# The weights' product of the aggregations in three f16 parts, and own rows counted in the matrix itself

## The chip, the cores and the metric

The program runs on one core of a Trainium2 chip. The metric is the device time of one execution in microseconds (us). TensorE does the matrix products, VectorE and ScalarE the work on rows, SyncE (SP) and GpSimd (POOL) issue transfers.

## The reference

Four graph layers over one graph of 3125 nodes, 256 features and 50000 edges follow one another, each with a residual and a normalisation. Two of them aggregate over the edges by a sum:

```
# three GCN convolutions (self-loops are added to the edges)
h = h @ W.T
msg = h[row] * (dinv[row] * dinv[col])[:, None]
out = segment_sum(msg, col) + b          # relu behind the first two

# gin: edges carry features e
e = relu(ea @ ee_w1 + ee_b1) @ ee_w2 + ee_b2
agg = segment_sum(x[src] + e, dst)
h = (1 + eps) * x + agg                  # then an MLP of three layers
```

The other two layers are attentions over the same edges; the change does not touch them.

## The kernel before, in words

The kernel first builds, block by block, a dense matrix of edge counts (3125 x 3125, f16) in DRAM, together with the sums of the edge features. A node block has P = 125 rows; there are NB = 25 blocks. `stage_aggregate` runs four times: g1, g2 and g3 for the three GCN convolutions (about 787 to 961, 961 to 1138 and 1138 to 1311 us) and gi for gin (about 1726 to 1901 us). In the profile the tiles of the first three are called g_..., those of the last gi_....

For each block, SyncE loads the block's columns of the count matrix into one of five slots of `a_ring` (`Ring.load`). TensorE multiplies the slot with `parts`, which holds the node rows as two f16 parts side by side, 2 x 256 columns: 25 products into one PSUM bank (line 829), and a 26th with the identity that adds the block's own row for the self-loop (line 831). ScalarE takes the low half out of PSUM (line 864, tile z_lo) and VectorE adds the high half to it (line 896, tile z). TensorE turns z with two transposes (line 840; in gin it turns er, the block's edge rows), ScalarE copies the turned block out (line 869, tile zt), TensorE multiplies it with the layer's 256 x 256 weights in f32 (line 848; each such product shows as two in the profile), and VectorE finishes the rows (line 911 and following; in gin 902 to 909).

This runs as a pipeline over blocks. In the step of block s each engine does part 0 of block s, part 1 of block s-1 and part 2 of block s-2, in that order: TensorE the 26 products of s, the transposes of s-1, the weights' product of s-2. The first five steps are written out; the other twenty are a loop of four rounds of five on every engine. Each engine runs its own program in order, and semaphores tie them: `s_agg` (products done), `s_zlo`, `s_z`, `s_tr` (turned), `s_zt`, `s_y` (weights' product done), `s_post` (finish has read it).

Two things stand in VectorE's program between steps. In g2 the argument `then` makes VectorE fold the weights of three later projections (`Projection.fold`) after the fifth step. In gin, behind two steps of every five, it computes the low f16 part of a piece of the MLP's weights (`low_weights`, line 929). `Own` holds a stage's weights and bias and loads them ahead of time.

Of the kernel before, what the change touches and what calls it, by code (L numbers as in the profile page):

```python
# [12 lines left out]
F32 = mybir.dt.float32  # L13
# [9 lines left out]
P = 125  # L23
# [7 lines left out]
GB = 5  # L31
# [626 lines left out]

class Own:


    def __init__(self, nc, ctx, name, w, bias, rb1=None, eps=None):
# [11 lines left out]
        self.s_w = sem(f"{name}_own")  # L674

    def load(self, sp):
        for tile, src in zip(self.into, self.src):
            sp.dma_start(tile[:], src).then_inc(self.s_w, 16)


class Projection:
# [71 lines left out]
def stage_aggregate(nc, k, name, ring, last_pass, parts, finish, own, out_parts=None, mw=None, then=()):  # L753
# [6 lines left out]
    with ExitStack() as ctx:  # L760
# [3 lines left out]
        a_ring = ring.tile  # L764
        before = ring.passes * NG * 16
        ring.passes += 1
        wt, brow, s_w, nw = own.wt, own.brow, own.s_w, own.many
        for projection in then:
            projection.scratch(nc, ctx)
        z_lo = sb("z_lo", [P, GB, D], F32)  # L770
        z = sb("z", [P, GB, D], F32)
        zt = sb("zt", [128, GB, 2, P], F32)
        t = sb("t", [P, D], F32)
        g = sb("g", [P, D], F32)
        s_agg, s_zlo, s_z, s_tr, s_zt, s_y, s_post = (sem(x) for x in (
            "agg", "zlo", "z", "tr", "zt", "y", "post"))
        ps_t = k.ps[:, 6, 0:2 * P].rearrange("p (h n) -> p h n", h=2)
        ps_y = k.ps[0:P, 7, 0:D]
        if gin:
# [6 lines left out]
        with nc.Block() as block:  # L786
# [32 lines left out]

            @block.tensor  # L820
            def _(pe):
                pe.wait_ge(s_w, 16 * nw)

                def step(s, i, it=None):
                    if at(s, 0):
                        pe.wait_ge(ring.loaded[i], before + 16 if it is None else it * 16 + (before + 16))
                        bank = BANK3[i]
                        for c in range(NB):
                            pe.matmul(k.ps[0:P, bank, :], a_ring[0:P, i, c * P:(c + 1) * P], parts[:, c, :],  # L829
                                      start=(c == 0), stop=False)  # L830
                        pe.matmul(k.ps[0:P, bank, :], k.ident16[:], blk(parts, s), start=False,  # L831
                                  stop=True).then_inc(s_agg, 1)
                    if at(s, 1):
                        j = slot(s, 1, i)
                        pe.wait_ge(s_z, s)
                        if not isinstance(s, int) or s >= 2:
                            pe.wait_ge(s_zt, s - 1)
                        src = er if gin else z
                        for h in range(2):
                            tr = pe.transpose(ps_t[:, h, :], src[:, j, h * 128:(h + 1) * 128], k.ident[0:P, 0:P])  # L840
                        tr.then_inc(s_tr, 1)
                    if at(s, 2):
                        j = slot(s, 2, i)
                        pe.wait_ge(s_zt, s - 1)
                        if not isinstance(s, int) or s >= 3:
                            pe.wait_ge(s_post, s - 2)
                        for h in range(2):
                            mm = pe.matmul(ps_y, zt[:, j, h, :], wt[:, h, :], start=(h == 0), stop=(h == 1))
                        mm.then_inc(s_y, 1)

                for i in range(GB):
                    step(i, i)
                with pe.Fori(1, NG) as it:
                    for i in range(GB):
                        step(it * GB + i, i, it)
                for i in range(2):
                    step(NB + i, i)

            @block.scalar
            def _(act):  # L860
                def step(s, i, it=0):
                    if at(s, 0):
                        act.wait_ge(s_agg, s + 1)
                        act.mul(z_lo[:, i, :], k.ps[0:P, BANK3[i], D:2 * D], 1.0 / LO).then_inc(s_zlo, 1)  # L864
# [16 lines left out]

            @block.vector
            def _(dve):
                dve.wait_ge(s_w, 16 * nw)
                if gin:
                    dve.tensor_scalar(rb1row[:], rb1row[:], 0.0, None, ALU.max)
                    dve.tensor_scalar(eps1[:], eps1[:], 1.0, None, ALU.add)
                    dve.drain()

                def step(s, i, it=None):  # L890
                    if at(s, 0):
                        if gin:
# [3 lines left out]
                        dve.tensor_tensor(z[:, i, :], k.ps[0:P, BANK3[i], 0:D], z_lo[:, i, :],  # L896
                                          ALU.add).then_inc(s_z, 1)
                    if at(s, 2):
                        b = s - 2
                        dve.wait_ge(s_y, s - 1)  # L900
                        if gin:
                            dve.scalar_tensor_tensor(t[:], blk(k.xs, b), eps1[:, 0:1], z[:, slot(s, 2, i), :],
                                                     ALU.mult, ALU.add)
                            dve.scalar_tensor_tensor(g[:], brow[:], col(k.deg1, b), ps_y, ALU.mult,
                                                     ALU.add).then_inc(s_post, 1)
                            dve.drain()
                            dve.tensor_tensor(blk(k.y, b), t[:], g[:], ALU.add)
# [3 lines left out]
                        dve.scalar_tensor_tensor(t[:], ps_y, col(k.dinv, b), brow[:], ALU.mult,  # L911
                                                 ALU.add).then_inc(s_post, 1)
                        dve.drain()
                        if finish == "gcn":
# [10 lines left out]
                def low_weights(i, it=0):  # L925
# [3 lines left out]
                    dve.scalar_tensor_tensor(blk(mw.lo, it * 2 + q), staged[:, q], mw.SCALE, blk(mw.hi, it * 2 + q), ALU.mult,  # L929
                                             ALU.subtract).then_inc(mw.s_lo, 1)  # L930

                for i in range(GB):
                    step(i, i)
                    if gin and i in (1, 3):
                        low_weights(i)
                for projection in then:
                    projection.fold(dve)
                with dve.Fori(1, NG) as it:
                    for i in range(GB):
                        step(it * GB + i, i, it)  # L940
                        if gin and i in (1, 3):
# [997 lines left out]
```

## Time and profile before

| what | value |
|---|---|
| time, median of 3 runs (lowest, highest) | 3235.17 us (3234.8, 3235.48) |
| the profiled execution's time | 3236.36 us |
| its span | 3234.7 us |
| granted TensorE clock, mean over the span | 0.952 |
| TensorE busy | 2821.1 us (87%) |
| VectorE busy | 2264.9 us (70%) |
| ScalarE busy | 1419.5 us (44%) |

A busy share is a mean over stages that have different limits, so what the change is worth is read from the four aggregations, some 700 us of the span. The granted clock is a share of full speed, 2.4 GHz; the other level is half of it. Products are pipelined, so the time from one product's start to the next one's is shorter than the duration of one.

### The profile page before, as it was taken

What the parts mean: (1) busy time and instruction counts of PE and PEld (TensorE: products, weight loads), DVE (VectorE), ACT (ScalarE), POOL (GpSimd) and SP (SyncE); (2) the same over time, 40 slices, a digit from 0 to 9 for tenths busy, and PEclk for the clock granted to TensorE, in tenths of its full rate; (3) what the DMA queues carried; (4) which work ended last, traced back from release to release, by engine and by line L of the source; (5) the groups of instructions that cost most, each with busy time, mean ns of one, the idle gap of its engine ahead of it and who ended that gap; (6) DMA issues with size and microseconds to landing.
All of it is one profiled execution on the core that took longest, in us unless ns stands there. A gap on an engine that the chain in (4) does not pass through costs nothing. (4 is left out here: it accounts for less than half of the span.)

```text
span 3234.7 us, 51863 instructions
## 1 busy us (share of the span) xinstructions
PE 2821.1 (87%) x13972; PEld 1940.0 (60%) x13973; DVE 2264.9 (70%) x4982; ACT 1419.5 (44%) x2839; POOL 79.4 (2%) x118
## 2 busy tenths in 40 slices
PE   4999999985999999688896979999977989878884
PEld 2544444442666666477784646676745777667673
DVE  5899999994223222789974447777758889588994
ACT  1455555552000100365552125666645566355552
POOL 0000010110000000000000001000000000000000
PEclk8999999997999999899998989999988999989997
DMA  2122333444333332433205521000033431333311
GB/s 69 51 91 91 112 122 120 130 150 147 120 113 128 121 111 94 150 113 117 90 26 171 170 68 20 0 0 0 0 107 106 127 110 50 124 116 110 99 50 40
DMA packets 195993, 302.02 MB, mean 93 GB/s; under 512 B 32997, under 2 KB 173332, under 8 KB 195892
## 3 DMA queue, kind: packets, MB, share of 16 engines
q1 hardware_dynamic: 184164, 254.31, 25.3%
q0 software_dynamic: 11728, 46.45, 4.0%
q8 instruction: 53, 0.87, 0.1%
q14 instruction: 48, 0.39, 0.0%
HBM read 252.71 MB, written 47.98 MB: 93 GB/s over the span
## 5 line engine op out<-in xcount | busy, mean ns | idle before, releaser
L1403 PE MATMUL ps<-h_att,t_p 125*125 125x257 f32 x3750 | 862.8, 389 | 93.5 <-DVE t_p L1357 63.4
L1403 PEld LDWEIGHTS ps<-h_att,t_p 125*125 125x125 f32 x3750 | 703.4, 191 | 245.4 <-DVE t_p L1357 105.3
L1261 ACT ACTIVATE t_e<-t_rrow,q 125x625 f32<-125x625 f32 x375 | 303.6, 810 | 282.7 <-DVE t_p L1357 279.7
L1357 DVE SCALAR_TENSOR_TENSOR t_p<-t_e,m_counts 125x625 f32<-125x625 f32 x375 | 299.1, 805 | 33.5 <-PE ps L1403 22.5
L1346 DVE TENSOR_TENSOR t_e<-t_e 125x1250 f32<-125x1250 f32 (+1 forms) x195 | 273.9, 1405 | 59.5 <-ACT t_e L1263 57.8
L829 PE MATMUL ps<-parts_a,a_ring 125*125 125x512 f16 x1250 | 281.1, 382 | 39.4 <-PEq L600 37.1
L1263 ACT ACTIVATE t_e<-t_rrow,q_slope 125x625 f32<-125x625 f32 x375 | 300.2, 801 | 0.0
L487 ACT ACTIVATE r_e<-ps 125x512 f32<-125x512 f32 x254 | 152.0, 598 | 325.7 <-PE ps L530 325.7
L425 DVE TENSOR_SCALAR marks<-t_iota,begin,key 125x1050 f16<-125x1050 uint16 x508 | 279.9, 551 | 0.1
L547 PE MATMUL ps<-r_e,dst_hot 125*42 125x257 f32 x1016 | 274.2, 392 | 0.0
L541 PE MATMUL ps<-marks,low_hot 125*128 125x504 f16 x1524 | 273.7, 314 | 0.0
L829 PEld LDWEIGHTS ps<-parts_a,a_ring 125*125 125x125 f16 x1250 | 171.7, 138 | 138.7 <-issue 43.1
L896 DVE TENSOR_TENSOR g_z<-ps,g_z_lo 125x256 f32<-125x256 f32 x75 | 31.8, 425 | 314.8 <-ACT g_z_lo L864 314.1
L1289 DVE SCALAR_TENSOR_TENSOR m_qmax<-m_masks,q,m_qmax 125x625 f32<-125x625 bf16 x288 | 249.3, 866 | 4.0 <-DVE m_qmax L1289 0.5
L864 ACT ACTIVATE g_z_lo<-ps 125x256 f32<-125x256 f32 x75 | 28.7, 383 | 468.7 <-PE ps L831 468.7
L529 PE MATMUL ps<-w_hi_e,f_hilo 128*125 128x256 f16 x508 | 132.7, 286 | 77.5 <-DVE f_hilo L402 72.9
L541 PEld LDWEIGHTS ps<-marks,low_hot 125*128 125x128 f16 x1524 | 131.0, 98 | 97.4 <-issue 3.2
L529 PEld LDWEIGHTS ps<-w_hi_e,f_hilo 128*125 128x125 f16 x508 | 69.4, 137 | 191.8 <-issue 148.4
L424 DVE TENSOR_SCALAR low_hot<-lo_iota,low 125x128 f16<-125x128 f16 x508 | 129.1, 254 | 60.1 <-PE ps L541 38.2
L547 PEld LDWEIGHTS ps<-r_e,dst_hot 125*42 125x42 f32 x1016 | 100.7, 119 | 110.4 <-issue 61.5
L1551 PE MATMUL ps<-mw_hi,m_ut_hi 128*125 128x512 f16 x400 | 154.7, 387 | 13.1 <-ACT m_ut_hi L1631 12.9
L829 PE MATMUL ps<-parts_c,a_ring 125*125 125x512 f16 x625 | 142.1, 385 | 26.0 <-PEq L1120 26.0
(247 smaller groups left out, 4108.7 us busy)
## 6 DMA issues: line engine op xcount, KB each, us to landing
a_ring<-a_dram SPq DMA_DIRECT2D x100, 781.2 KB, 4.3
m_masks<-m_dram SPq DMA_DIRECT2D x75, 781.2 KB, 5.9
m_counts<-a_dram SPq DMA_DIRECT2D x75, 781.2 KB, 4.5
ea<-in_eaT SPq DMA_DIRECT2D x255, 125.0 KB, 2.1
a_dram<-a_out POOLq DMA_DIRECT2D x25, 781.2 KB, 3.9
m_dram<-m_out POOLq DMA_DIRECT2D x25, 781.2 KB, 3.9
gi_staged<-in_L_gnn_w SPq DMA_DIRECT2D x10, 512.0 KB, 5.9
xs<-in_x POOLq DMA_DIRECT2D x1, 3125.0 KB, 35.2
```

Of the source, the lines that this page charges most:

```text
L425: dve.tensor_scalar(marks[:, i], k.t_iota[:].rearrange("p c w -> p (c w)"), begin, key[:, tile[i]], ALU.add, ALU.is_equal).then_inc(s_mark ...
L529: pe.matmul(mlp[:, i], f_hilo[:, i, :], w_hi[:], start=True, stop=False, skip_group_check=True)
L541: mm = pe.matmul(k.ps[:, 3 * h + m, 0:(end - c) * W], low_hot[:, i, :], marks[:, i, c * W:end * W], start=(first and i == 0 and m < 2), st ...
L547: mm = pe.matmul(esum(h), dst_hot[:, i, :], r[:, i, :], start=False, stop=False, skip_group_check=True)
L829: pe.matmul(k.ps[0:P, bank, :], a_ring[0:P, i, c * P:(c + 1) * P], parts[:, c, :], start=(c == 0), stop=False)
L1261: act.activation(e[:, m, 0, c % 2, :], rrow[:, 0].rearrange("p j n -> p (j n)"), ACT.Exp, bias=k.q[:, c:c + 1])
L1263: act.activation(e[:, m, 1, c % 2, :], rrow[:, 1].rearrange("p j n -> p (j n)"), ACT.Exp, bias=k.q_slope[:, c:c + 1]).then_inc(s_e, 1)
L1289: dve.scalar_tensor_tensor(qmax[:], chunk(masks, c), k.q[:, c:c + 1], qmax[:], ALU.add, ALU.max).then_inc(s_max, 1)
L1346: dve.tensor_tensor(x, x, e[:, m, 1, 0:many, :], ALU.max).then_inc(s_x, 1)
L1357: dve.scalar_tensor_tensor(p[:, p_slot(g, c)], e[:, m, 0, c % 2, :].rearrange("p (j n) -> p j n", j=GB), 1.0, chunk(counts, c), ALU.min, A ...
L1403: mm = pe.matmul(k.ps[0:P, j, 0:D + 1], p[:, p_slot(g, c), j, :], k.h[:, c, :], start=(c == 0), stop=(c == NB - 1))
L1551: pe.matmul(ps_m[1][:, n, :], ut_hi[:, 0, c, :], part_w[:, c, n * 512:(n + 1) * 512], start=(c == 0 and part_w is w2_hi), stop=False, skip ...
```

## The change

- The weights' product: VectorE splits the f32 weights, times 64, into a high and a low f16 part at the start of a stage (`Own.split`). For each block VectorE finds the largest magnitude of every row (`top`), ScalarE scales the row by 256 over it (a new instruction, `up`), TensorE turns it, ScalarE writes the high f16 part, VectorE the low one (`zt_lo`), and TensorE makes three f16 products for each half: high by high, high by low, low by high. VectorE's finish takes the scales out again (`down`).
- The identity product goes. VectorE adds the identity to the block's own 125 columns of the count matrix in the ring (`loops`), in the step before the block's products; TensorE waits for that (`s_loop`) in place of the load.
- VectorE's loop over the last twenty steps is written out.

The diff, cut to its core:

```diff
 class Own:
+    def split(self, dve):
+        dve.wait_ge(self.s_w, 16 * self.many)
+        dve.tensor_scalar(self.w_hi[:], self.wt[:], self.SCALE, None, ALU.mult)
+        dve.drain()
+        dve.scalar_tensor_tensor(self.w_lo[:], self.wt[:], self.SCALE, self.w_hi[:], ALU.mult, ALU.subtract)
+        dve.drain().then_inc(self.s_split, 1)
...
             def _(pe):
-                pe.wait_ge(s_w, 16 * nw)
+                pe.wait_ge(own.s_split, 1)
...
-                        pe.wait_ge(ring.loaded[i], before + 16 if it is None else it * 16 + (before + 16))
+                        pe.wait_ge(s_loop, s + 1)
...
-                        pe.matmul(k.ps[0:P, bank, :], k.ident16[:], blk(parts, s), start=False,
-                                  stop=True).then_inc(s_agg, 1)
+                        mm.then_inc(s_agg, 1)
...
+                        pe.wait_ge(s_zs, s)
...
                         for h in range(2):
-                            mm = pe.matmul(ps_y, zt[:, j, h, :], wt[:, h, :], start=(h == 0), stop=(h == 1))
+                            for part_z, part_w in ((zt_hi, own.w_hi), (zt_hi, own.w_lo), (zt_lo, own.w_hi)):
+                                mm = pe.matmul(ps_y, part_z[:, j, h, :], part_w[:, h, :],
...
             def _(act):
...
+                    if at(s, 0):
+                        act.wait_ge(s_top, s + 1)
+                        rows = er if gin else z
+                        act.activation(rows[:, i, :], rows[:, i, :], ACT.Copy, scale=up[:, i:i + 1]).then_inc(s_zs, 1)
                     if at(s, 1):
                         act.wait_ge(s_tr, s)
...
-                        act.copy(zt[:, slot(s, 1, i)], ps_t).then_inc(s_zt, 1)
+                        act.copy(zt_hi[:, slot(s, 1, i)], ps_t).then_inc(s_zhi, 1)
...
             def _(dve):
-                dve.wait_ge(s_w, 16 * nw)
+                own.split(dve)
...
+                def loops(s, i, it):
+                    dve.wait_ge(ring.loaded[i], it * 16 + (before + 16))
+                    own_block = a_ring[0:P, i, s * P:(s + 1) * P]
+                    dve.tensor_tensor(own_block, own_block, k.ident16[:], ALU.add).then_inc(s_loop, 1)
+
+                def top(i, rows):
+                    dve.drain()
+                    dve.tensor_reduce(zmax[:, i:i + 1], rows, AX.X, ALU.max, apply_absolute_value=True)
+                    dve.drain()
+                    dve.tensor_scalar(zmax[:, i:i + 1], zmax[:, i:i + 1], 1e-30, None, ALU.max)
+                    dve.drain()
+                    dve.reciprocal(up[:, i:i + 1], zmax[:, i:i + 1])
+                    dve.drain()
+                    dve.tensor_scalar(up[:, i:i + 1], up[:, i:i + 1], own.TOP, None, ALU.mult).then_inc(s_top, 1)
...
                     if at(s, 0):
+                        if s + 1 < NB:
+                            loops(s + 1, (i + 1) % GB, (s + 1) // GB)
...
+                        top(i, er[:, i, :] if gin else z[:, i, :])
+                    if at(s, 1):
...
+                        dve.wait_ge(s_zhi, s)
+                        dve.tensor_tensor(zt_lo[:, j], ps_t, zt_hi[:, j], ALU.subtract).then_inc(s_ztlo, 1)
...
+                loops(0, 0, 0)
                 for i in range(GB):
                     step(i, i)
...
                 for projection in then:
                     projection.fold(dve)
-                with dve.Fori(1, NG) as it:
+                for it in range(1, NG):
```

Three places show how instructions move. Names: L-numbers are lines of the kernel at hand; ISA and REGISTER_ALU are register work of a loop.

TensorE, one step of the loop in g2, before:

```order
L829 MATMUL ps<-parts_b,a_ring 125x512 x25
L831 ISA
L831 MATMUL ps<-parts_b,ident 125x512
L840 MATMUL ps<-ident,g_z 128x125 x2
L848 MATMUL ps<-g_w,g_zt 125x256 x2
```

The same step of the change:

```order
L845 MATMUL ps<-parts_b,a_ring 125x512 x25
L856 MATMUL ps<-ident,g_z 128x125 x2
L866 MATMUL ps<-g_w_hi,g_zt_hi 125x256
L866 MATMUL ps<-g_w_lo,g_zt_hi 125x256
L866 MATMUL ps<-g_w_hi,g_zt_lo 125x256
L866 MATMUL ps<-g_w_hi,g_zt_hi 125x256
L866 MATMUL ps<-g_w_lo,g_zt_hi 125x256
L866 MATMUL ps<-g_w_hi,g_zt_lo 125x256
```

The identity product is gone, and six products with f16 parts stand where two with f32 operands stood.

VectorE in g2, from the end of the fold (its last reduction and memset) into the sixth step, before:

```order
L719 TENSOR_REDUCE p_w<-p_prod 128x2 x2
L721 MEMSET p_base 125x2
L938 UNCONDITIONAL_BRANCH
L938 ISA
L896 TENSOR_TENSOR g_z<-ps,g_z_lo 125x256
L900 REGISTER_ALU
L911 ISA
L911 SCALAR_TENSOR_TENSOR g_t<-ps,dinv,g_bias 125x256
L915 REGISTER_ALU
L915 TENSOR_SCALAR g_g<-g_t,dinv_lo 125x256
```

The same place of the change:

```order
L731 TENSOR_REDUCE p_w<-p_prod 128x2 x2
L733 MEMSET p_base 125x2
L918 TENSOR_TENSOR a_ring<-a_ring,ident 125x125
L939 TENSOR_TENSOR g_z<-ps,g_z_lo 125x256
L923 TENSOR_REDUCE g_zmax<-g_z 125x1
L925 TENSOR_SCALAR g_zmax<-g_zmax 125x1
L927 RECIPROCAL g_up<-g_zmax 125x1
L929 TENSOR_SCALAR g_up<-g_up 125x1
L946 TENSOR_TENSOR g_zt_lo<-ps,g_zt_hi 128x250
L961 SCALAR_TENSOR_TENSOR g_down<-g_zmax,dinv 125x1
L965 SCALAR_TENSOR_TENSOR g_t<-ps,g_down,g_bias 125x256
L969 TENSOR_SCALAR g_g<-g_t,dinv_lo 125x256
```

The addition to the ring (L918), which block 6 of TensorE needs, now stands behind the fold and in front of block 5's z; the register work between VectorE's instructions is gone.

VectorE in gin, one step of the loop with its piece of the MLP's weights, before:

```order
L894 TENSOR_TENSOR gi_er<-gi_e_in,gi_rb 125x256
L895 REGISTER_ALU
L896 TENSOR_TENSOR gi_z<-ps,gi_z_lo 125x256
L902 ISA
L902 SCALAR_TENSOR_TENSOR gi_t<-xs,gi_eps,gi_z 125x256
L904 ISA
L904 SCALAR_TENSOR_TENSOR gi_g<-gi_bias,deg,ps 125x256
L907 REGISTER_ALU
L907 TENSOR_TENSOR y<-gi_t,gi_g 125x256
L909 REGISTER_ALU
L909 TENSOR_REDUCE mw_ymax<-y 125x1
```

Such a step of the change, from the maximum of the edge rows on:

```order
L923 TENSOR_REDUCE gi_zmax<-gi_er 125x1
L925 TENSOR_SCALAR gi_zmax<-gi_zmax 125x1
L927 RECIPROCAL gi_up<-gi_zmax 125x1
L929 TENSOR_SCALAR gi_up<-gi_up 125x1
L946 TENSOR_TENSOR gi_zt_lo<-ps,gi_zt_hi 128x250
L950 TENSOR_SCALAR gi_down<-gi_zmax 125x1
L951 SCALAR_TENSOR_TENSOR gi_t<-xs,gi_eps,gi_z 125x256
L953 SCALAR_TENSOR_TENSOR gi_g<-gi_bias,deg,gi_t 125x256
L956 SCALAR_TENSOR_TENSOR y<-ps,gi_down,gi_g 125x256
L959 TENSOR_REDUCE mw_ymax<-y 125x1
L983 SCALAR_TENSOR_TENSOR mw_lo<-gi_staged,mw_hi 128x1024
L918 TENSOR_TENSOR a_ring<-a_ring,ident 125x125
```

Six instructions stand between z and gi_t that did not, one of them behind ScalarE's work, and the addition to the ring follows the MLP's piece.

## Rows read from the trace of the kernel before

**Rows 1.** Windows view, two aggregations: us, PE, PEld, DVE, ACT, POOL busy, clock, DMA

```profile
786.00:961.00 175.00, 170.35 (x800) 112.56 (x800) 49.94 (x126) 16.42 (x50) 0.00 (x0) 0.98 0.34 116
...
1725.00:1901.00 176.00, 171.07 (x800) 112.85 (x800) 74.42 (x164) 26.06 (x61) 0.10 (x1) 0.98 0.43 139
```

**Rows 2.** Timeline, one block of the first aggregation: start, us, instruction, idle before

```profile
945.69 0.38 PE L831 MATMUL ps<-parts_a,ident 125*125 x1
...
946.10 0.38 ACT L864 ACTIVATE g_z_lo<-ps 125x256 f32<-125x256 f32 x1 [6.04 <-PE ps L831]
...
946.12 1.03 PE L848 MATMUL ps<-g_w,g_zt 128*125 128x256 f32 x4
...
946.98 5.56 PE L829 MATMUL ps<-parts_a,a_ring 125*125 125x512 f16 x25
...
947.96 0.35 DVE L915 TENSOR_SCALAR g_g<-g_t,dinv_lo 125x256 f32<-125x256 f32 x1 [0.18 <-issue]
...
952.38 0.38 PE L831 MATMUL ps<-parts_a,ident 125*125 x1
```

**Rows 3.** Timeline, TensorE, the MLP's third layer in f16 parts

```profile
1979.77 0.27 PE L1567 MATMUL ps<-m_w_hi,m_ut_hi 128*125 128x256 f16 x1
1979.88 0.27 PE L1567 MATMUL ps<-m_w_lo,m_ut_hi 128*125 128x256 f16 x1
1979.88 0.14 PEld L1569 LDWEIGHTS ps<-m_w_hi,m_ut_lo 128*125 128x125 f16 x1
```

**Rows 4.** Timeline, VectorE, a finish in straight code of gin

```profile
1747.07 0.48 DVE L902 SCALAR_TENSOR_TENSOR gi_t<-xs,gi_eps,gi_z 125x256 f32<-125x256 f32 x1 [0.24 <-PE ps L848]
1747.47 0.48 DVE L904 SCALAR_TENSOR_TENSOR gi_g<-gi_bias,deg,ps 125x256 f32<-125x256 f32 x1
1748.04 0.42 DVE L907 TENSOR_TENSOR y<-gi_t,gi_g 125x256 f32<-125x256 f32 x1
```

**Rows 5.** Groups by line, whole run: shapes, count, busy us, mean ns, idle before

```profile
L909 DVE TENSOR_REDUCE mw_ymax<-y (+1 forms) x25 | 10.5, 420 | 3.3
...
L1677 DVE TENSOR_SCALAR m_rs<-m_mv 125x1 f32<-125x1 f32 x75 | 11.5, 154 | 5.8
...
L1027 ACT ACTIVATE xs<-xs,p_shift,rstd (+1 forms) x50 | 30.1, 602 | 0.0
...
L1616 ACT CAST m_ht_hi<-ps 128x250 f16<-128x250 f32 x25 | 10.1, 404 | 0.7 <-PE ps L1519 0.7
...
L1718 DVE TENSOR_TENSOR m_ht_lo<-ps,m_ht_hi 128x250 f16<-128x250 f32 x25 | 10.5, 419 | 40.4 <-ACT m_ht_hi L1616 40.4
...
L929 DVE SCALAR_TENSOR_TENSOR mw_lo<-gi_staged,mw_hi 128x1024 f32 (+1 forms) x10 | 12.2, 1215 | 0.8 <-ACT mw_hi L873 0.8
```

**Rows 6.** Timeline, the second aggregation, around the fold

```profile
997.84 1.43 DVE L716 TENSOR_TENSOR p_prod<-p_w,p_wqk 128x256 f32<-128x256 f32 x4
...
1008.12 0.06 DVE L721 MEMSET p_base<- 125x2 f32 x1
...
1008.90 0.43 PE L840 MATMUL ps<-ident,g_z 125*128 125x125 f32 x2 [0.68 <-DVE g_z L896]
```

**Rows 7.** Timeline, the ends of three aggregations

```profile
960.34 0.42 DVE L586 SCALAR_TENSOR_TENSOR parts_b<-parts_b,g_g 125x256 f16<-125x256 f16 x1
...
1303.77 0.38 PE L831 MATMUL ps<-parts_a,ident 125*125 x1
...
1310.14 0.43 DVE L922 BATCH_NORM_STATS2 stats<-xs 125x6 f32<-125x256 f32 x1
...
1892.82 0.38 PE L831 MATMUL ps<-parts_c,ident 125*125 x1
...
1900.22 0.42 DVE L909 TENSOR_REDUCE mw_ymax<-y 125x1 f32<-125x256 f32 x1
```

**Rows 8.** Timeline and windows view, the second aggregation's beginning

```profile
961.29 8.51 PE L829 MATMUL ps<-parts_b,a_ring 125*125 125x512 f16 x25 [2.36 <-PEq L786]
...
961.00:967.00 6.00, 5.71 (x14) 3.19 (x15) 0.00 (x0) 0.00 (x0) 0.00 (x0) 0.50 0.42 99
```

More of the change, by code:

```diff
@@ L674, in __init__ @@
         self.s_w = sem(f"{name}_own")
+        self.w_hi = sb(f"{name}_w_hi", [128, 2, D], F16)
+        self.w_lo = sb(f"{name}_w_lo", [128, 2, D], F16)
+        self.s_split = sem(f"{name}_split")
     def load(self, sp):
@@ L766, in stage_aggregate @@
         ring.passes += 1
-        wt, brow, s_w, nw = own.wt, own.brow, own.s_w, own.many
+        brow = own.brow
         for projection in then:
             projection.scratch(nc, ctx)
-        z_lo = sb("z_lo", [P, GB, D], F32)
+        z_lo = sb("z_lo", [P, 3, D], F32)
         z = sb("z", [P, GB, D], F32)
-        zt = sb("zt", [128, GB, 2, P], F32)
+        zmax = sb("zmax", [P, GB], F32)
+        down = sb("down", [P, GB], F32)
+        up = sb("up", [P, GB], F32)
+        zt_hi = sb("zt_hi", [128, GB, 2, P], F16)
+        zt_lo = sb("zt_lo", [128, GB, 2, P], F16)
         t = sb("t", [P, D], F32)
         g = sb("g", [P, D], F32)
-        s_agg, s_zlo, s_z, s_tr, s_zt, s_y, s_post = (sem(x) for x in (
-            "agg", "zlo", "z", "tr", "zt", "y", "post"))
+        s_agg, s_loop, s_zlo, s_top, s_zs, s_tr, s_zhi, s_ztlo, s_y, s_post = (sem(x) for x in (
+            "agg", "loop", "zlo", "top", "zs", "tr", "zhi", "ztlo", "y", "post"))
         ps_t = k.ps[:, 6, 0:2 * P].rearrange("p (h n) -> p h n", h=2)
@@ L847, in step @@
                         for h in range(2):
-                            mm = pe.matmul(ps_y, zt[:, j, h, :], wt[:, h, :], start=(h == 0), stop=(h == 1))
+                            for part_z, part_w in ((zt_hi, own.w_hi), (zt_hi, own.w_lo), (zt_lo, own.w_hi)):
+                                mm = pe.matmul(ps_y, part_z[:, j, h, :], part_w[:, h, :],
+                                               start=(h == 0 and part_z is zt_hi and part_w is own.w_hi),
+                                               stop=(h == 1 and part_z is zt_lo))
                         mm.then_inc(s_y, 1)
@@ L895, in step @@
                         dve.wait_ge(s_zlo, s + 1)
[L896 to L897 removed]
+                        dve.tensor_tensor(z[:, i, :], k.ps[0:P, BANK3[i], 0:D], z_lo[:, BANK3[i], :], ALU.add)
+                        top(i, er[:, i, :] if gin else z[:, i, :])
+                    if at(s, 1):
+                        j = slot(s, 1, i)
+                        dve.wait_ge(s_zhi, s)
+                        if not isinstance(s, int) or s >= GB + 1:
+                            dve.wait_ge(s_y, s - GB)
+                        dve.tensor_tensor(zt_lo[:, j], ps_t, zt_hi[:, j], ALU.subtract).then_inc(s_ztlo, 1)
                     if at(s, 2):
[L899 to L900 removed]
+                        b, j = s - 2, slot(s, 2, i)
                         if gin:
[L902 to L904 removed]
+                            dve.tensor_scalar(down[:, j:j + 1], zmax[:, j:j + 1], 1.0 / (own.SCALE * own.TOP), None, ALU.mult)
+                            dve.scalar_tensor_tensor(t[:], blk(k.xs, b), eps1[:, 0:1], z[:, j, :], ALU.mult, ALU.add)
+                            dve.drain()
+                            dve.scalar_tensor_tensor(g[:], brow[:], col(k.deg1, b), t[:], ALU.mult, ALU.add)
+                            dve.drain()
+                            dve.wait_ge(s_y, s - 1)
+                            dve.scalar_tensor_tensor(blk(k.y, b), ps_y, down[:, j:j + 1], g[:], ALU.mult,
                                                      ALU.add).then_inc(s_post, 1)
[L906 to L907 removed]
                             dve.drain()
@@ L910, in step @@
                             return
-                        dve.scalar_tensor_tensor(t[:], ps_y, col(k.dinv, b), brow[:], ALU.mult,
+                        dve.scalar_tensor_tensor(down[:, j:j + 1], zmax[:, j:j + 1], 1.0 / (own.SCALE * own.TOP),
+                                                 col(k.dinv, b), ALU.mult, ALU.mult)
+                        dve.drain()
+                        dve.wait_ge(s_y, s - 1)
+                        dve.scalar_tensor_tensor(t[:], ps_y, down[:, j:j + 1], brow[:], ALU.mult,
                                                  ALU.add).then_inc(s_post, 1)
```

16 lines of the change are left out of this document (9 added, 7 removed).

## The prediction

> **What bounds the kernel now.** Read the stretches of the aggregations first: in the first one TensorE is busy 170.35 of 175 us at a granted clock of 0.98, VectorE 49.94; in the last, gin, 171.07 of 176 against 74.42 [rows 1]. So TensorE sets the time there; VectorE is idle for 71% of the first stage and for 58% of gin. Then the timeline of one block [rows 2]: from one identity product to the next 945.69 to 952.38, 6.69 us, with no idle time. The 25 products of the block take 5.40 (946.98 to 952.38), 0.216 each; the identity product and the two turns 0.43, so 0.216 and 0.22; the four f32 passes of the weights' product 0.86 (946.12 to 946.98). The four stages hold 100 such blocks. Everything is summed against the profiled execution's own 3236.36 us; the median of the runs shown is 1.2 lower.
>
> **TensorE's share of the change.** The identity product goes: 0.216. The f32 product of four passes becomes six f16 products of 256 columns. The MLP runs the same form, the triple high-high, low-high, high-low, and there products start 0.11 apart [rows 3]: six take 0.66 against 0.86, 0.20 less. The new block is 6.69 - 0.216 - 0.20 = 6.27. Between the ends of a stage's first and last block lie 22 weights' products (three come later, in its tail), so a stage gains 25 x 0.216 + 22 x 0.20 = 9.8, four stages 39.2.
>
> **VectorE's share.** T is the end of a block's products, T = 0 below. A new instruction behind a drain starts about 0.09 after the one before ends where code is straight (gi_g ends 1747.95, y starts 1748.04), without a drain 0.08 before its end (gi_t 1747.07 for 0.48, gi_g 1747.47) [rows 4]. In the loop of before the same gap is 0.18 [rows 2]; the loop is written out now and the register instructions between are gone, so I take 0.09. ScalarE's partial sum takes 0.38 [rows 2], z 0.42 more, so 0.87. The maximum of rows: a reduction 0.42 and three instructions on one column of 0.155 [rows 5] with four gaps, so 2.1. Then VectorE waits for ScalarE, which scales the row block, and only then makes the turned high part. The scaling has one pointer operand; nearest are 0.38 without any [rows 2] and 0.60 with two [rows 5]; I take 0.51, both ends moving VectorE by 0.1. The high part, 0.40 [rows 5], ends at 3.1. The low part is of the MLP's form, 0.42 [rows 5]: 3.5. Then "down" and the four instructions of the finish as before, five gaps: 5.5. The self-loops' addition for the block after next (125 columns, between 0.155 for one column and 0.42 for 256; by a line 0.28) follows: 5.8. VectorE's next work comes with the next partial sum at 6.27 + 0.42 = 6.7, and TensorE asks for the self-loops at 6.27 + 0.22 + 0.65 = 7.1. In the three GCN stages everything is hidden, with 0.9 us of cover; past that each 0.1 costs 2.4 us a stage.
>
> In gin a cycle from z to z is: z and maximum 1.63, ScalarE 0.99, low part, down, three instructions and the final maximum 2.44, self-loops 0.20, edge rows 0.34 = 5.6. Two blocks in five add the MLP weights' low part, 1.21 [rows 5], 1.14 with its overlap: on average 6.03 against 6.27. A block with it ends 0.5 late, the plain blocks behind it make that up; I charge 0.5 us for the whole stage.
>
> **What it adds at the ends of a stage.** Start: VectorE splits the weights before TensorE may begin: a conversion of 512 columns (between 0.35, the 256-column one [rows 2], and 0.69; I take 0.43), the subtraction (0.42 for 256 columns [rows 7] and 1.21 for 1024 [rows 5] give 0.69 by a line), two drains, and the first self-loops, 0.28. That is 1.5 us, with nothing beside it; in gin two small instructions more, 2.0. Together 6.5. End: behind the last block VectorE does z and maximum (2.1), waits (3.1), low part (3.5), three finishes of 2.1 (GCN), 1.8 (the third) or 2.2 (gin), and one low part more in between. That ends at 10.1, 9.2 and 10.3. Before, the ends lay 8.0 behind the last products (952.76 to 960.76), 6.4 (1304.15 to 1310.57) and 7.4 (1893.20 to 1900.64) [rows 7]. So 2.1 twice (the second stage ends as the first), 2.8 and 2.9: 9.9.
>
> **The fold.** In the second stage VectorE folds three projections after its fifth block, 997.84 to 1008.18, 10.3 us. Before, TensorE could run on a whole block meanwhile and waited 0.68 for z [rows 6]. Now the self-loops of the block after next stand behind the fold: block 5 has them, block 6 has not. VectorE reaches the fold at T + 5.5, ends it at 15.8, adds the loops at 16.1; TensorE wants them at 7.0. It stands 9.1 us, 8.4 more than before. What is queued behind that wait on TensorE: the products of block 6, then the turns and weights' product of the blocks before, so all of it; loads for the ring wait for TensorE too, but five slots are full. The clock: after a pause of 2.36 us and a thin tail the second stage began at a granted clock of 0.50, and its first block took 8.51 us against 5.56 [rows 8, 2]. I price the restart after the fold at 2 us, between none and that row's 3.0, since dense blocks run before it.
>
> **Sum.** 39.2 - 6.5 - 9.9 - 8.4 - 2.0 - 0.5 = 11.9 us faster: 3224.5 by the profiled execution, 3223 for the median. The times of the rivals are by the profiled execution, too.
>
> **Rivals.**
> *VectorE becomes the bound (slower).* If the gap behind each dependent instruction stays the loop's 0.18, seven gaps add 0.63 to gin's cycle: 6.66, 0.39 over TensorE's 6.27, 9.4 us over 24 blocks. Tails have 13 to 19 gaps, 6.0 us in all; the fold comes 0.8 later. 11.9 - 16.2 = -4.3: 3241. It decides from a gap of 0.12 on, where gin's cycle passes 6.27; at 0.2 the GCN stages follow. For it: a GCN block has 12 VectorE instructions where it had 5, in one chain on one engine. Against it: [rows 4], inside the same function. The Trainium skill (VectorE: DVE Perf Modes, The DRAIN you can't avoid) puts a drain of about the instruction's time less 266 ns behind each, and advises fewer instructions. Under it gin's seven gaps would be 0.93 together and its cycle about 6.3, some 3 us lost: 3227 to 3228; here it asks 0.21 behind gi_g, where the trace has 0.09.
> *Weight loads pace the short products.* A load of such a part lasts 0.14 [rows 3]; were that the step, six would take 0.84, the gain per product 0.02, 88 times 0.18 = 16 us less in all: 3240. The starts 0.11 apart speak against it.
> *gin alone loses it.* If the plain blocks do not make up what the two longer ones lose, since the ring, edge rows and weights' parts hang on one another, ten blocks cost up to 0.9 each: 9 us, 3233.
> *More is gained.* If the clock holds through the stall, and the split runs faster than its row, 3 to 4 us: 3221. This lies in the forecast's own range.
>
> **From chances to numbers.** Forecast, with its own range of 3216 to 3230: 0.58. VectorE the bound: 0.22. gin alone: 0.13. Loads: 0.07. A measurement of this kernel can tell about 0.2% from no change, 6.5 us. Faster by more than that is the forecast alone, 0.58. Within it lie gin alone, the loads, and VectorE as the bound while the gap stays below 0.19, a third of its chance: 0.27. Slower are the rest of that rival, gaps of 0.19 and more: 0.15. The range leaves these out, and a little at its low end, where the clock holds and the split costs nothing: 3214 to 3241.
>
> **What would show it.** Blocks of the GCN stages 6.27 us apart with VectorE's idle time before z near 0.9; gin 6.3. Six short products 0.11 apart. One pause of TensorE near 9 us, released by the self-loops after the fold, with a lower clock behind it. TensorE's first product 1.5 us later in a stage. The forecast is wrong if TensorE waits for self-loops in every block, if gaps between VectorE's instructions are 0.15 or more, or if f16 products start more than 0.13 apart.

## The result and the profile after

| what | before | after |
|---|---|---|
| time, median of 6 runs each on one chip (lowest, highest) | 3235.32 us (3233.48, 3236.7) | 3222.41 us (3220.0, 3227.63) |
| the profiled execution's time; its span | 3236.36; 3234.7 | 3220.0; 3218.4 |
| granted TensorE clock, mean | 0.952 | 0.949 |
| TensorE, VectorE, ScalarE busy | 2821.1, 2264.9, 1419.5 | 2781.8, 2426.8, 1469.0 |

The ratio is 0.9961, with a 95% interval of 0.995 to 0.9971: 12.9 us faster, where 11.9 were predicted. The comparison by profiled executions, 16.4 us, flatters the change by some 3.4: the one after is the fastest of its six, 2.4 under their median, and the one before lies 1.0 over its own.

The same two stages as in [rows 1], now of 169 us each (columns: the stretch, its length, then busy time of TensorE, its weight loads, VectorE, ScalarE and POOL, the granted clock, the DMA share and GB/s):

```profile
784.00:953.00 169.00, 160.31 (x825) 108.44 (x825) 90.91 (x303) 28.78 (x75) 0.00 (x0) 0.96 0.35 121
1716.00:1885.00 169.00, 160.85 (x825) 108.86 (x825) 113.05 (x340) 38.34 (x85) 0.00 (x0) 0.96 0.45 145
```

TensorE is still the engine that is nearly always busy; VectorE went from 49.94 to 90.91 us in the first stage and from 74.42 to 113.05 in gin.

One block of the second stage, as [rows 2] showed one of before (timeline; start, duration, engine, line, tiles, in brackets the idle time ahead and what ended it):

```profile
1015.23 0.38 PE L856 MATMUL ps<-ident,g_z 125*128 125x125 f32 x2
1015.45 0.27 PE L866 MATMUL ps<-g_w_hi,g_zt_hi 128*125 128x256 f16 x1
1015.56 0.27 PE L866 MATMUL ps<-g_w_lo,g_zt_hi 128*125 128x256 f16 x1
...
1015.85 0.42 DVE L939 TENSOR_TENSOR g_z<-ps,g_z_lo 125x256 f32<-125x256 f32 x1 [0.94 <-ACT g_z_lo L884]
...
1016.10 5.56 PE L845 MATMUL ps<-parts_b,a_ring 125*125 125x512 f16 x25
1016.35 0.42 DVE L923 TENSOR_REDUCE g_zmax<-g_z 125x1 f32<-125x256 f32 x1
1016.84 0.15 DVE L925 TENSOR_SCALAR g_zmax<-g_zmax 125x1 f32<-125x1 f32 x1
...
1017.50 0.51 ACT L888 ACTIVATE g_z<-g_z,g_up 125x256 f32<-125x256 f32 x1 [1.68 <-DVE g_up L929]
1017.91 0.35 ACT L893 CAST g_zt_hi<-ps 128x250 f16<-128x250 f32 x1
1018.29 0.42 DVE L946 TENSOR_TENSOR g_zt_lo<-ps,g_zt_hi 128x250 f16<-128x250 f32 x1 [0.83 <-ACT g_zt_hi L893]
...
1018.86 0.48 DVE L965 SCALAR_TENSOR_TENSOR g_t<-ps,g_down,g_bias 125x256 f32<-125x256 f32 x1
1019.44 0.35 DVE L969 TENSOR_SCALAR g_g<-g_t,dinv_lo 125x256 f32<-125x256 f32 x1
...
1020.74 0.23 DVE L918 TENSOR_TENSOR a_ring<-a_ring,ident 125x125 f16<-125x125 f16 x1
1021.50 0.38 PE L856 MATMUL ps<-ident,g_z 125*128 125x125 f32 x2
```

From one turn to the next it is 1015.23 to 1021.50, 6.27 us. The short products start 0.11 apart. VectorE's chain of the maximum runs with gaps of 0.08, then it waits 0.83 for ScalarE; the self-loops that TensorE asks for behind its six products, at 1022.37, are in the ring at 1020.97. VectorE is idle for 0.94 before z here, 1.15 before the next z.

The place of the fold, where [rows 6] had a stall of 0.68 (timeline):

```profile
992.35 0.27 PE L866 MATMUL ps<-g_w_hi,g_zt_lo 128*125 128x256 f16 x1
...
1001.12 0.06 DVE L733 MEMSET p_base<- 125x2 f32 x1
1001.25 0.23 DVE L918 TENSOR_TENSOR a_ring<-a_ring,ident 125x125 f16<-125x125 f16 x1
...
1001.53 7.60 PE L845 MATMUL ps<-parts_b,a_ring 125*125 125x512 f16 x25 [8.91 <-DVE a_ring L918]
```

TensorE stands 8.91 us, released by the self-loops behind the fold's last memset, and the block behind it takes 7.60 against 5.56. The granted clock over that block is 0.73 (windows view; columns as above):

```profile
1001.53:1008.97 7.44, 7.44 (x26) 4.40 (x27) 3.44 (x12) 0.76 (x2) 0.00 (x0) 0.73 0.00 0
```

The start of the second stage (timeline):

```profile
953.28 0.43 DVE L687 TENSOR_SCALAR g_w_hi<-g_w 128x512 f16<-128x512 f32 x1 [0.37 <-PEq L802]
953.78 0.69 DVE L689 SCALAR_TENSOR_TENSOR g_w_lo<-g_w,g_w_hi 128x512 f16<-128x512 f32 x1
954.59 0.36 DVE L918 TENSOR_TENSOR a_ring<-a_ring,ident 125x125 f16<-125x125 f16 x2
...
954.96 0.66 PE L845 MATMUL ps<-parts_b,a_ring 125*125 125x512 f16 x1 [3.89 <-DVE a_ring L918]
```

**Where the time went**, from both traces. A stage is cut at ScalarE's first and last partial sum (z_lo): before the first stand VectorE's split and TensorE's first block, behind the last the tail.

| term, all four stages, us | predicted | measured |
|---|---|---|
| products removed or shortened, less gin's charge | 39.2 - 0.5 | 39.9 |
| stall and restart at the fold | -8.4 - 2.0 | -9.9 |
| tails | -9.9 | -10.2 |
| starts: TensorE's first product later | -6.5 | -6.6 |
| clock in the four first blocks | 0 | +1.4 |
| sum | 11.9 | 14.6 |

The first row is 9.79, 9.79, 9.79 and 9.65 between the partial sums (158.69 to 148.90 in the first stage; the second without its fold) and 0.86 for the identity products of the four first blocks, 0.216 each [rows 2]. From TensorE's first product to the first partial sum the four stages took 32.29 us before and 30.01 after; less that 0.86, this is the 1.4. At the fold the partial sums stand 17.38 apart, 11.1 more than usual; before, this step was already 1.2 longer than the others (7.87 against 6.69), which leaves 9.9. The other 1.8 of the profiled difference of 16.4 lie outside the four stages, in code that the change leaves as it was.

### The profile page after: what moved, and what is told of

Same layout as the page of the kernel before. It is cut to its first block and busy times, and to the rows that moved or that the text cites. A ratio compares the mean times of both kernels' runs of the same rounds, so it can differ in the third digit from the quotient of the medians.

```text
span 3218.4 us, 53024 instructions
## 1 busy us (share of the span) xinstructions
PE 2781.8 (86%) x14072; PEld 1927.0 (60%) x14073; DVE 2426.8 (75%) x5690; ACT 1469.0 (46%) x2939; POOL 79.7 (2%) x118
## 5 line engine op out<-in xcount | busy, mean ns | idle before, releaser
L1606 PE MATMUL ps<-mw_hi,m_ut_hi 128*125 128x512 f16 x400 | 154.2, 386 | 10.4 <-ACT m_ut_hi L1686 10.2
L1686 ACT ACTIVATE m_ut<-ps,mw_cols 128x125 f32<-128x125 f32 x400 | 145.6, 497 | 21.1 <-PE ps L1597 21.1
```

The costliest lines, as they stand in the source:

```text
L1606: pe.matmul(ps_m[1][:, n, :], ut_hi[:, 0, c, :], part_w[:, c, n * 512:(n + 1) * 512], start=(c == 0 and part_w is w2_hi), stop=False, skip ...
```

## The experiments

All are medians of 5 to 11 runs, beside runs of the kernel before on the same chip, with the ratio's 95% interval. The kernel before took 3237.5 us beside the first four, 3239.3 beside the next four and 3239.0 beside the last two.

**The ring's part alone.** The kernel before, with this:

```diff
-                        pe.matmul(k.ps[0:P, bank, :], k.ident16[:], blk(parts, s), start=False,
-                                  stop=True).then_inc(s_agg, 1)
+                        mm.then_inc(s_agg, 1)
...
+                            loops(s + 1, (i + 1) % GB, (s + 1) // GB)
...
-                with dve.Fori(1, NG) as it:
+                for it in range(1, NG):
```

> The kernel before with the ring's part alone: the identity product is gone, VectorE adds the identity in the ring and its loop is written out; the weights' product stays in f32. My theory, that both parts of the change gain on TensorE and pay on VectorE: 100 x 0.216 = 21.6 us gained; TensorE waits about 6.0 us for the self-loops behind the fold where it waited 0.68 before (5.3 lost) and restarts at a lower clock (1.5 lost); each start 0.3 later (1.2). Sum 13.6 faster than before, 3222 us, as fast as the whole change. Rival, that the f16 parts carry the gain and the identity product cost little: within 3 us of before.

Measured: 3224.96 us, ratio 0.9959 (0.9945 to 0.9972), 12.6 faster. Blocks are 6.48 apart. Timeline at the fold:

```profile
1003.58 0.23 DVE L893 TENSOR_TENSOR a_ring<-a_ring,ident 125x125 f16<-125x125 f16 x1
...
1003.86 0.69 PE L829 MATMUL ps<-parts_b,a_ring 125*125 125x512 f16 x1 [6.14 <-DVE a_ring L893]
```

The ring alone is as fast as the whole change, and the stall is the 6 us expected: the self-loops behind the fold make it, not the f16 parts. With the parts it is 8.91, as VectorE then reaches the fold later.

**The f16 parts alone.** The changed kernel with the identity product kept:

```diff
-                        pe.wait_ge(s_loop, s + 1)
+                        pe.wait_ge(ring.loaded[i], before + 16 if it is None else it * 16 + (before + 16))
...
-                            loops(s + 1, (i + 1) % GB, (s + 1) // GB)
```

> The whole change but for the ring: the identity product stays on TensorE, no self-loops by VectorE. My theory: 88 x 0.20 = 17.6 us gained on TensorE; tails 9.9 lost, starts 5.4 lost by the split but some 2.6 of it won back by a better clock behind the pause; the fold holds the rows' maxima of the next block, so that TensorE waits about 5 us for turned rows (4.4 lost) and 1.0 for the clock; gin 0.5. Sum 1 us slower than before, 3233 to 3239 us. Rival, that the f16 parts carry the gain: 3222 to 3225 us.

Measured: 3238.73 us, ratio 1.0003 (0.9994 to 1.0012): no difference. Between the first and the last partial sum the first, third and fourth stage take 154.08, 154.08 and 154.07 against 158.69 and the two like it, 4.6 each earned as worked out, 18.4 in all. The ends of the stages take it back: by the two traces the tails lose 9.8, the starts 4.5 and the fold 7.1, while the first blocks give back 0.8. The prediction's own terms said as much, 17.6 for the parts against 9.9 for tails and some 5 for splits, but it never set them side by side. The stall is there too, at another wait (timeline): TensorE wants to turn the next block, and the low part and the maximum that this needs stand behind the fold.

```profile
1011.04 0.65 PE L857 MATMUL ps<-ident,g_z 125*128 125x125 f32 x2 [5.83 <-DVE g_zt_lo L939]
```

**The folds apart.** The changed kernel, but one projection in each GCN stage, folded behind the first step:

```diff
+                    if i == 0:
+                        for projection in then:
+                            projection.fold(dve)
-                for projection in then:
-                    projection.fold(dve)
...
-            stage_aggregate(nc, k, "g2", ring, False, pb, "gcn", owns[1], out_parts=pa, then=[p1, p3, p4])
...
+            stage_aggregate(nc, k, "g2", ring, False, pb, "gcn", owns[1], out_parts=pa, then=[p1])
```

> The changed kernel, but the three folds stand apart: one each in the first, second and third stage, behind the first block, where VectorE has nothing else to do. My theory: the stall of 8.9 us and the restart of 2.0 behind it go, three folds of about 3.3 us lie beside the second block and delay the third block's self-loops by at most 0.8 each: 9 to 11 us faster than the changed kernel, 3211 to 3213.5 us. Rival, that the pause costs little because later blocks or the clock make it up: within 3 us of the changed kernel's 3222.

Measured: 3214.34 us, ratio 0.993 (0.9916 to 0.9943), 23.2 faster than before and some 10 faster than the changed kernel by its ratio. The third stage's fold (timeline):

```profile
1139.15 1.42 DVE L728 TENSOR_TENSOR p_prod<-p_w,p_wqk 128x256 f32<-128x256 f32 x4
1140.65 1.28 DVE L731 TENSOR_REDUCE p_w<-p_prod 128x2 f32<-128x512 f32 x2
...
1142.01 0.23 DVE L918 TENSOR_TENSOR a_ring<-a_ring,ident 125x125 f16<-125x125 f16 x1
...
1142.61 5.56 PE L845 MATMUL ps<-parts_a,a_ring 125*125 125x512 f16 x25
```

The block behind the fold starts without a wait and at full speed. Only the longer fold of p1, in the second stage, costs: 150.45 us between the partial sums against 148.90. So the stall of 8.9 and the slow block's 2.0 were the price of where the fold stood, and the rival, that later blocks make it up, falls.

**VectorE's loop kept.** The changed kernel, but:

```diff
-                for it in range(1, NG):
+                with dve.Fori(1, NG - 1) as it:
```

with the last round written out behind it.

> The changed kernel, but VectorE's steps 5 to 19 stay a loop; the last round is written out. Theory of the prediction's first rival: the gap between dependent instructions becomes 0.18 us; a gin cycle on VectorE is 6.03 + 0.63 = 6.66 against TensorE's 6.27, 0.39 for each of 15 looped blocks, 6 us; the first three stages have 1.15 us of idle time left and lose nothing: 3227 to 3230. Rival, that register work of a loop is hidden: as the changed kernel, 3222. A second rival, that gaps in a loop hold all four stages: over 3240.

Measured: 3224.81 us, ratio 0.996 (0.9946 to 0.9973): as the changed kernel. My theory missed: gin lost 1.2 us between its partial sums (150.28 against 149.04), not 6. VectorE in the loop (timeline):

```profile
1034.21 0.15 DVE L929 TENSOR_SCALAR g_up<-g_up 125x1 f32<-125x1 f32 x1
...
1036.42 0.35 DVE L972 TENSOR_SCALAR g_g<-g_t,dinv_lo 125x256 f32<-125x256 f32 x1 [0.17 <-issue]
...
1038.60 0.23 DVE L918 TENSOR_TENSOR a_ring<-a_ring,ident 125x125 f16 x1 [0.76 <-issue]
```

The gap of 0.18 of [rows 2] is not one of every dependent instruction in a loop. The maximum's chain, which addresses the same place in every round, keeps 0.08, and so in most blocks does g_t, whose wait follows the round but whose addresses do not. Gaps of 0.16 to 0.18 stand, behind a drain, ahead of instructions that have an address of the round, such as g_g. The ring's addition has 0.21 to 0.77 in the GCN stages, in time in which VectorE would have been idle. That it is the address which decides is read from these rows; no run changes it alone. At the fold the partial sums stand 18.49 apart instead of 17.38, another 1.1. In gin a plain block takes 5.92 on VectorE and one with a piece of the MLP's weights 6.73 (z to z), 6.24 on average, just under TensorE's 6.27.

**Extra work for VectorE.** The changed kernel, with n = 2, 3 and 6 in the first, second and third stage:

```diff
+                        if GB < s < NB:
+                            for n in range(EXTRA[name]):
+                                dve.tensor_reduce(spare[:, n:n + 1], t[:], AX.X, ALU.max)
```

> The changed kernel with idle reductions of 256 columns added to VectorE's finish in blocks 3 to 22 of each stage: 2 a block in the first stage, 3 in the second, 6 in the third, some 0.34 us each (0.42 less 0.08 of overlap). My theory, that VectorE's work beside the blocks is free up to its idle time and then counts in full: in the changed kernel's trace that idle time is 1.15 us a block, so the first stage (0.7 more) keeps its length, the second (1.05) does too, the third (2.1) loses 0.9 for each of some 19 blocks, 17 us in all. By the cover of 0.9 that the prediction worked out, the second would lose 3 and the third 23. Rival, that work of VectorE slows TensorE's products beside it or that each instruction counts: the first stage 13 us longer, the second 20, the third 39.

Measured: 3237.19 us, ratio 0.9995 (0.9986 to 1.0005), so some 11 more than the changed kernel, not 17. The first stage kept its 148.90 between partial sums; in the second the blocks stay at 6.27 (one is 6.32). In the third they go to 6.68 (timeline):

```profile
1245.16 5.61 PE L849 MATMUL ps<-parts_a,a_ring 125*125 125x512 f16 x25 [0.20 <-DVE a_ring L922]
...
1249.45 2.03 DVE L983 TENSOR_REDUCE g_spare<-g_t 125x1 f32<-125x256 f32 x6
...
1251.56 0.23 DVE L922 TENSOR_TENSOR a_ring<-a_ring,ident 125x125 f16<-125x125 f16 x1
...
1251.84 0.65 PE L849 MATMUL ps<-parts_a,a_ring 125*125 125x512 f16 x2 [0.20 <-DVE a_ring L922]
```

Six reductions add 2.0 to VectorE's block and 0.41 to TensorE's, so the cover there was 1.6: the third stage's finish is shorter, and its idle time before z in the changed kernel is 1.46, not the 1.15 I reckoned with. That makes 7.1 us; another 0.6 at the fold and 4.1 in the tails, where 11 of the reductions stand, give 11.8. That VectorE's work slows the products beside it is ruled out by the first stage; the cost begins where the idle time ends.

**Without the maxima.** The changed kernel, with no maximum and no scaling of rows, which go into the f16 parts as they are:

```diff
-                        act.activation(rows[:, i, :], rows[:, i, :], ACT.Copy, scale=up[:, i:i + 1]).then_inc(s_zs, 1)
+                        act.sem_inc(s_zs, 1)
...
-                    dve.tensor_scalar(up[:, i:i + 1], up[:, i:i + 1], own.TOP, None, ALU.mult).then_inc(s_top, 1)
+                    dve.drain().then_inc(s_top, 1)
```

> The changed kernel without the maxima of rows and without ScalarE's scaling: rows go to f16 parts as they are, which leaves that part of the computation out. My theory: within the blocks the maxima lie under TensorE's products and cost nothing; they cost in the tails (1.6 us of VectorE and some 0.6 of the wait for ScalarE in each of four) and ahead of the fold (2.2): 11 us faster than the changed kernel, 23 to 24 faster than before. Rival, that the maxima cost in every block: each 0.1 us a block would be 10 us, so over 20 faster than the changed kernel. Second rival, that they are hidden in the tails too: 2 us.

Measured: 3221.67 us, ratio 0.9946 (0.9932 to 0.9959), some 5 faster than the changed kernel by the two ratios, half of the 11 expected. Within the stages the blocks stay 6.27 apart, so the maxima cost nothing there. The first stage's tail went from 9.92 to 8.54 us (942.98 to 952.90, now 947.49 to 956.03), the fold's interval from 17.38 to 15.36. This tail gains 1.4 and not 2.2, because VectorE then waits for ScalarE instead (timeline):

```profile
947.91 0.42 DVE L931 TENSOR_TENSOR g_z<-ps,g_z_lo 125x256 f32<-125x256 f32 x1 [2.85 <-ACT g_z_lo L884]
948.95 0.42 DVE L938 TENSOR_TENSOR g_zt_lo<-ps,g_zt_hi 128x250 f16<-128x250 f32 x1 [0.62 <-ACT g_zt_hi L892]
```

All four tails gain 5.5 and the fold 2.0. Against that, the starts come 0.7 later, as this kernel sets the maxima to a constant there, and the four first blocks took 1.5 longer in this execution.

**Splits ahead.** The folds apart, and:

```diff
+                    if i == 1 and ahead is not None:
+                        ahead.split(dve)
...
-                own.split(dve)
+                if not is_split:
+                    own.split(dve)
```

> The kernel with the folds apart, and the split of the second and third stage's weights done one stage ahead, behind the second block. My theory: each of the two starts is 1.2 us earlier, 2.4 in all, so some 12.5 us faster than the changed kernel, about 25 faster than before. Rival, that the clock at a start takes it back (the pause is shorter, the products begin at the half clock all the same) : as the kernel with the folds apart, 23 faster than before.

Measured: 3212.22 us, ratio 0.992 (0.9907 to 0.9934). The third stage starts (timeline):

```profile
1126.42 0.36 DVE L919 TENSOR_TENSOR a_ring<-a_ring,ident 125x125 f16<-125x125 f16 x2 [0.37 <-PEq L802]
...
1126.80 1.51 PE L845 MATMUL ps<-parts_a,a_ring 125*125 125x512 f16 x3 [2.58 <-DVE a_ring L919]
```

The pause is 2.58 instead of 3.90, so the 1.3 is gained in the trace; the two ratios differ by 0.001, less than their intervals. The rival, that the clock takes it back, does not show: the four first blocks take 30.61 us against 30.52 with the folds apart.

**The tail in another order.** That kernel, with TensorE's last rounds written out and

```diff
+                            if late and c == 16:
+                                turn(s, i)
+                                weigh(s, i)
...
+                        if s == NB - 1:
+                            low(s, i)
+                            post(s, i)
```

> That kernel, with the last steps of a stage in another order: TensorE turns block 23 and multiplies block 22 with the weights among the products of the last block, VectorE finishes block 22 under them and block 23 while ScalarE works on the last one. My theory: tails are VectorE's chain, which keeps its instructions but has 2.5 us of them under the last products; the tail falls from 10.1 to 8.4, 7 us in four stages, about 32 faster than before. Rival, that the tail is set by the last block's own chain (maximum, scale, turn, parts, product, finish, some 7 us) and the work before it hid in its waits: within 2 us of the run before this one.

Measured: 3211.86 us, ratio 0.9914 (0.99 to 0.9927), not to be told from the run before. From the last partial sum but one to the first stage's end it is 15.41 against 16.20 us, 0.8, where I had worked out 1.7. The chain of the last block sets the end now (timeline):

```profile
951.78 0.43 PE L871 MATMUL ps<-ident,g_z 125*128 125x125 f32 x2 [2.28 <-ACT g_z L909]
...
953.80 0.45 PE L883 MATMUL ps<-g_w_hi,g_zt_hi 128*125 128x256 f16 x1 [1.59 <-issue]
954.04 0.42 PE L883 MATMUL ps<-g_w_lo,g_zt_hi 128*125 128x256 f16 x1
...
955.35 0.48 DVE L1002 SCALAR_TENSOR_TENSOR g_t<-ps,g_down,g_bias 125x256 f32<-125x256 f32 x1 [1.59 <-PE ps L883]
```

VectorE, ahead of its work for once, waits 1.59 for the last product, whose parts start 0.21 apart instead of 0.11. TensorE, with little to do since the last block, is at the half clock by then (windows view):

```profile
953.80:955.35 1.55, 1.51 (x6) 1.11 (x6) 0.00 (x0) 0.00 (x0) 0.00 (x0) 0.50 0.00 0
```

The ends of the four stages gain 2.9 us by the traces, not 7, and the four first blocks took 1.2 longer in this execution. The rival was half right.

**The ring's part with the folds apart**, the first and the third edit together:

> The ring's part alone (weights' product in f32), with the folds apart as in the run of that name. My theory, that the f16 parts earn little beyond what they cost at the ends of a stage: the ring's part alone was 12.6 us faster than before, of which its stall behind the fold had cost 7.9 (14.38 us from one partial sum to the next where 6.48 is usual); folds apart give back 7 to 8 of that: 19 to 21 us faster than before, against 23 for the whole change with folds apart, so the parts earn 2 to 4 us. Rival, that the parts still earn what they save on TensorE (17.6): some 6 us faster than before at most. Second rival, that they earn nothing: 23.

Measured: 3219.58 us, ratio 0.9937 (0.9924 to 0.9951), 19.5 faster than before, against 23.2 for the whole change with folds apart; the intervals overlap. The two traces do not show a difference in the stretch that the change touches: from VectorE's last work ahead of the first stage to the end of gin it is 790.78 to 1882.11 here and 788.64 to 1880.25 there, 1091.3 and 1091.6 us. It is one execution of each, and the four first blocks alone differ by 1.1 (31.63 and 30.52). So the f16 parts earn nothing that can be told from these runs (2.3 us by the two ratios, whose intervals overlap); the rival, that they earn the 17.6 that they save on TensorE, falls.

**The other tail in the GCN stages only:**

> The version with folds apart, splits ahead and the reordered tail, the reordering in the three GCN stages only; gin ends as in the changed kernel. My theory from the two traces: reordering gave some 0.8 us a GCN stage (15.4 against 16.2 from the last but one partial sum to the end of the first stage) and nothing in gin, where the last partial sum came 1.6 later: 2 us faster than the version without reordering, 27 to 29 faster than before. Rival, that it is lost in what the starts' clock varies by: no difference that can be told, 25 to 27.

Measured: 3211.3 us, ratio 0.9916 (0.9902 to 0.9929). Its premise on gin was wrong: gin, too, ended sooner with the reordering, 15.39 against 16.34. The three versions with splits ahead cannot be told apart, and each beats both kernels, the changed one by some 13 to 15 us; some 10 of that came with the folds' place alone.

## Why the prediction was right, and where it missed

**TensorE's share** held: blocks 6.27 apart, short products 0.11 apart. Between the partial sums a GCN stage gained 9.79, and 0.22 more in its first block, 10.0 where 9.8 was worked out: the weights' product gained 0.21 rather than 0.20, 0.8 us in all.

**VectorE's cover** held: mostly 0.94 to 1.46 us of idle time before z in the GCN stages, 0.75 at the least, where 0.9 was worked out, and the extra reductions showed that work within it costs nothing. The scaling took the 0.51 chosen between 0.38 and 0.60; the high part 0.35, the self-loops 0.23, each 0.05 under their guess. Gaps in the maximum's chain were 0.08. The Trainium skill (VectorE: DVE Perf Modes, The DRAIN you can't avoid) puts a drain of about the instruction's duration less 266 ns behind each instruction; an estimate from that is 0.21 behind g_t of 0.48 us. The trace has 0.10 there (ends 1019.34, g_g starts 1019.44), so the measurement decides against it here.

**gin** was charged 0.5 and lost 0.14 between its partial sums. Its cycle of 6.03 was a slip of the sum, which gives 6.06 (5.6 and two fifths of 1.14); that moves one rival's price by 0.7 us and the forecast not at all.

**The fold** cost 9.9 more than before, instead of 10.4: a stall of 8.91 (9.1 less the shorter instructions) and a block of 7.60 instead of 5.56, which is the 2 us chosen between none and 3.0. That both are the price of the fold's place was only argued then; the run with folds apart shows it.

**Tails and starts** were 10.2 and 6.6, worked out as 9.9 and 6.5.

**The step that missed** is the clock of the first blocks. The sum held it as it was; it came out 1.4 us better, half of the 2.7 by which the traced stages beat the sum. The rest is the weights' product (0.8), gin (0.4) and the fold (0.5), less 0.4 in tails and starts. That the medians differ by nearly the 11.9 of the sum is in part luck, as it was reckoned by profiled executions, which differ by 16.4. Windows of the first blocks, from TensorE's first product to the first partial sum, before:

```profile
786.90:794.10 7.20, 7.20 (x27) 4.33 (x28) 0.00 (x0) 0.00 (x0) 0.00 (x0) 0.80 0.09 28
961.30:970.05 8.75, 8.75 (x27) 5.01 (x28) 0.00 (x0) 0.00 (x0) 0.00 (x0) 0.66 0.60 120
1138.07:1145.50 7.43, 7.43 (x27) 4.45 (x28) 0.00 (x0) 0.00 (x1) 0.00 (x0) 0.78 0.00 1
1725.70:1734.55 8.85, 8.85 (x27) 5.07 (x28) 0.63 (x3) 0.00 (x1) 0.00 (x0) 0.65 0.70 172
```

and after:

```profile
786.43:794.08 7.65, 7.64 (x26) 4.50 (x27) 0.00 (x0) 0.00 (x0) 0.00 (x0) 0.73 0.03 11
954.96:961.98 7.02, 7.02 (x26) 4.23 (x27) 0.00 (x0) 0.00 (x0) 0.00 (x0) 0.80 0.66 125
1134.30:1142.09 7.79, 7.79 (x26) 4.58 (x27) 0.00 (x0) 0.00 (x0) 0.00 (x0) 0.72 0.00 0
1718.48:1726.03 7.55, 7.55 (x26) 4.45 (x27) 0.42 (x1) 0.00 (x1) 0.00 (x0) 0.74 0.78 198
```

A window that is part at 1.2 and part at 2.4 GHz shows a mean between. Two of the four are shorter after, two longer. The kernel with VectorE's loop kept, whose starts are those of the changed kernel, has 7.26, 8.51, 8.16 and 7.23: 31.16 in all against 30.01. In the other eight traces without the identity product it is 30.52 to 32.17, and the mean of all nine is 31.4, as much as before has without that product (32.29 less 0.86). So the 1.4 is how this one execution fell, and no gain of the change.

**The rivals.** VectorE did not become the bound. With its loop kept it comes within 0.03 us of it in gin, but the rival's price, 0.18 behind each of seven instructions, was wrong: three of them pay it, those with an address of the round (gi_g, y and the final maximum). Weight loads do not pace the short products, and gin did not lose alone.

What stays open is the remaining difference outside the four stages, 1.8 us by the profiled executions. It is less than the changed kernel's own runs spread, 7.6 us.

## What to carry to other kernels

Work taken from the engine that sets the pace is earned in full, and work given to the other is free up to its idle time in one block; but the ends of a stage, and each place where the other engine has a lump of its own, pay for all of it, and here they took back 26.7 of 39.9 us. When one engine is made to wait for another in every block, first list the lumps in the program of the engine waited for, and move them where it idles: that was worth some 10 us, the change itself 12.9. Try the parts of a change alone, as one of them may earn nothing.

## What the runs showed of the hardware that I had not expected

- The first block of a stage, the same 25 products behind a pause of 3.9 us or more, took 7.02 to 8.64 us in the traces of the changed kernel and of those that start a stage as it does. The Trainium skill (TensorE: Matmul & The Clock Gate, Part 1: The HAM clock gate) says that how many products run at the lower clock at a start differs between runs of one kernel. These traces, one execution of each kernel, fit that: the first stage's block took 7.65 us in the changed kernel and 7.26 in the one with VectorE's loop kept, which starts alike.
- In a loop, VectorE's gap behind a drain depends on the instruction: 0.08 us where operands stay in place, 0.16 to 0.18 ahead of one with an address of the round, 0.21 to 0.77 ahead of the ring's addition in the GCN stages; written out, nearly all have 0.08 to 0.10.
- In every tail of the changed kernel's trace the last six products come at the half clock (granted 0.50), so that they start 0.21 apart, where in a block it is 0.11. It need not be so: in one tail of the run without the maxima they start 0.11 apart.
